# Cross-attention: key squares on ScalarE, tail rows as alternating 64-row tiles behind the total's sums

## The edit

The square of the centred keys is an activation of ScalarE, ahead of the evacuation of the same chunk's values, and no longer a product on GpSimd. In a tail unit, each of the 16 heads has a matmul over 64 rows for the tail's own rows and one over the other 64 rows for the DCA rows, in turn, into two banks; so have the counts of the tail. The counts of `total` are put with the unit before the tail, ahead of the tail's matmuls, and the wait for VectorE's last addition with them.

```diff
                     act.sem_inc(s[stage], PROJ)
+                act.sem_inc(s["ksq"], PROJ)
...
+                def square(i, n):
+                    i, n = at(i, n, PROJ)
+                    act.wait_ge(s["kb"], projected(i, n))
+                    act.wait_ge(s["krd"], projected(i, last_user(n)))
+                    nc.scalar.activation(sq[:, buf(n)], kc[:, buf(n)], ACT.Square).then_inc(s["ksq"], 1)
+
...
                 def first(guarded):
+                    square(0, 0)
                     y_high(0, 2)
                     v_evac(0, 0)
+                    square(0, 1)
                     y_high(0, 3)
                     v_evac(0, 1)
                     seeds(0, [0, 1])
+                    square(0, 2)
                     v_evac(0, 2)
                     y_high(0, 4)
                     k_evac(0, 0)
+                    square(0, 3)
                     v_evac(0, 3)
                     y_high(0, 5)
                     k_evac(0, 1)
@@ -1066,6 +1077,7 @@
                             k_evac(i, turned.pop(0))
                         for j in range(3):
                             if j < len(project):
+                                square(i, project[j])
                                 v_evac(i, project[j])
                             if j < len(turned):
                                 k_evac(i, turned[j])
...
-                def square(i, n):
-                    i, n = at(i, n, PROJ)
-                    pool.wait_ge(s["kb"], projected(i, n))
-                    pool.wait_ge(s["krd"], projected(i, last_user(n)))
-                    nc.gpsimd.tensor_tensor(sq[:, buf(n)], kc[:, buf(n)], kc[:, buf(n)], ALU.mult).then_inc(s["ksq"], 1)
-
                 def chunks(i, group, room):
-                    project, high = projections(group + 2, room), projections(group + 3, room)
-                    for j in range(3):
-                        if j < len(project):
-                            square(i, project[j])
-                        if j < len(high):
-                            y_low(i, high[j])
+                    for n in projections(group + 3, room):
+                        y_low(i, n)
 
                 def first(guarded):
-                    square(0, 0)
-                    y_low(0, 2)
-                    square(0, 1)
-                    y_low(0, 3)
-                    square(0, 2)
-                    y_low(0, 4)
-                    square(0, 3)
-                    y_low(0, 5)
+                    for n in range(2, 6):
+                        y_low(0, n)
                     chunks(0, 0, GR)
 
                 def steps(i, room, guarded):
@@ -1335,27 +1330,49 @@
 
                 def weighted(i, u, latest):
                     half = u // CH
-                    pe.wait_ge(s["ex"], unit(i, u))
-                    pe.wait_ge(s["ve"], projected(i, latest if tail(u) else u))
+                    if not tail(u):
+                        pe.wait_ge(s["ex"], unit(i, u))
+                        pe.wait_ge(s["ve"], projected(i, u))
                     if column(u) == 0:
                         pe.wait_ge(s["oe"], i * 2 + (half + 1))
                     if tail(u):
-                        pe.wait_ge(s[f"vd{half}"], i * 16 + 16)
-                    for n in range(2 if tail(u) else 1):
-                        bank = V_BANK if n else O_BANK
+                        last = weighted_tail(u, half)
+                    else:
                         for k in range(KD):
                             for r in range(4):
                                 h = k // 2 * 8 + r * 2 + k % 2
-                                v = g.v_last[:, half, n, h, :] if tail(u) else g.v[:, (u - half) % VBUFS, h, :]
-                                last = pe.matmul(psum[r * HD:(r + 1) * HD, bank, k * SQ:(k + 1) * SQ], v,
+                                last = pe.matmul(psum[r * HD:(r + 1) * HD, O_BANK, k * SQ:(k + 1) * SQ],
+                                                 g.v[:, (u - half) % VBUFS, h, :],
                                                  probs[:, buf(u), place(h) * SQ:(place(h) + 1) * SQ],
-                                                 start=(k == 0 and (column(u) == 0 or n == 1)), stop=tail(u), skip_group_check=True)
-                    if tail(u):
-                        for n, bank in ((1, V_BANK), (0, O_BANK)):
-                            last = counts(bank, g.counted[:, half * 2 + n], probs[:, buf(u), :], n == 1)
-                        pe.wait_ge(s["pa"], added(i, u - 1))
-                        last = counts(O_BANK, g.counted[:, 4], total[:], True)
+                                                 start=(k == 0 and column(u) == 0), stop=False, skip_group_check=True)
+                    if column(u) == LAST - 1:
+                        tail_ready(i, u + 1, latest)
+                        pe.wait_ge(s["pa"], added(i, u))
+                        last = counts(O_BANK, g.counted[:, 4], total[:], False)
                     last.then_inc(s["pv"], 1)
+
+                def tail_ready(i, u, latest):
+
+                    pe.wait_ge(s["ex"], unit(i, u))
+                    pe.wait_ge(s["ve"], projected(i, latest))
+                    pe.wait_ge(s[f"vd{u // CH}"], i * 16 + 16)
+
+                def weighted_tail(u, half):
+
+                    parts = [(n, slice(first, first + SQ), (O_BANK, V_BANK)[n])
+                             for n, first in enumerate((TAIL_ROWS[half], DCA_ROWS[half]))]
+                    for k in range(KD):
+                        for r in range(4):
+                            h = k // 2 * 8 + r * 2 + k % 2
+                            for n, rows, bank in parts:
+                                pe.matmul(psum[r * HD:(r + 1) * HD, bank, k * SQ:(k + 1) * SQ], g.v_last[rows, half, n, h, :],
+                                          probs[rows, 2, place(h) * SQ:(place(h) + 1) * SQ],
+                                          start=(k == 0 and n == 1), stop=True, skip_group_check=True)
+                    for r in range(4):
+                        for n, rows, bank in parts:
+                            last = pe.matmul(psum[r * HD:(r + 1) * HD, bank, KD * SQ:2 * KD * SQ], g.counted[rows, half * 2 + n],
+                                             heads_in(probs[rows, 2, :], r), start=False, stop=True, skip_group_check=True)
+                    return last
 
                 def counts(bank, rows, src, stop):
 
```

More of the change, by code:

```diff
@@ L1084, in _ @@
             def _(pool):
-                pool.sem_inc(s["ksq"], PROJ)
                 pool.sem_inc(s["ylo"], PROJ + EARLY)
```

## What the kernel has to compute

```python
x = x + xattn(layernorm(x), ctx)            # x: 16 x 64 x 512, ctx: 16 x 1601 x 256
x = x + attn(layernorm(x)); x = x + ffn(layernorm(x))
# xattn, 16 heads of 32:
y_dca, y_main = y[:, -16:], y[:, :-16]
q = ln((x @ Wq + bq) per head)
k = ln((y_main @ Wk + bk) per head); v = y_main @ Wv + bv
k_dca, v_dca = the same from y_dca with Wkv_dca
ctx = softmax(q k' * SCALE) v + softmax(q k_dca' * SCALE) v_dca
return ctx @ Wo + bo
```

## The kernel as it stood

| what | value |
|---|---|
| median of 3 runs | 1425.36 us (1422.78 to 1426.85) |
| the profiled execution | 1422.92 us, span 1421.1 us |
| TensorE busy, of the span | 1320.9 us (93%) |
| VectorE, ScalarE, GpSimd busy | 1016.6 us (72%), 734.4 us (52%), 630.8 us (44%) |
| the same, 420 to 700 us | TensorE 276.4, VectorE 210.3, ScalarE 160.3, GpSimd 143.5 of 280 us |
| squares on GpSimd (L1101) | 200, mean 1466 ns, 293.1 us in all |
| value evacuations on ScalarE, 128x512 (L1010) | 192, mean 587 ns |
| weighted values on TensorE (L1350) | 105.7 us for 6144 records of whole chunks |

### Profiler output for the unedited kernel

One profiled execution on the slowest core, in us unless ns is written; L12 is line 12 of the kernel. 1 busy time (PEld: TensorE's weight loads), 2 busy tenths in 40 slices (PEclk: granted clock), 3 DMA queues, 4 the chain that ended last, 5 costly groups with the idle time before them and its releaser, 6 DMA issues. The chain is left out here.

```text
span 1421.1 us, 42538 instructions
## 1 busy us (share of the span) xinstructions
PE 1320.9 (93%) x16104; PEld 1077.8 (76%) x16104; DVE 1016.6 (72%) x1811; ACT 734.4 (52%) x1335; POOL 630.8 (44%) x554
## 2 busy tenths in 40 slices
PE   6879999999999999999999999999999899974896
PEld 3467888788888878888887888788787677754795
DVE  7847787777777777776777787777767666666764
ACT  2335555555565555565555555555564333334653
POOL 2336454554646454554635454554544312111465
PEclk9989999999999999999999999999999899986999
DMA  7041110210110120111112110210100100006886
GB/s 264 15 169 68 45 32 17 95 30 19 65 51 29 32 90 22 32 40 73 32 31 74 39 32 17 96 32 17 68 27 2 65 1 32 31 36 208 215 186 139
DMA packets 35099, 91.27 MB, mean 64 GB/s; under 512 B 4039, under 2 KB 7626, under 8 KB 33418
## 3 DMA queue, kind: packets, MB, share of 16 engines
q1 hardware_dynamic: 28064, 72.38, 15.3%
q0 software_dynamic: 6432, 16.32, 5.1%
q10 hardware_dynamic: 434, 0.08, 0.0%
HBM read 71.93 MB, written 36.01 MB: 76 GB/s over the span
## 5 line engine op out<-in xcount | busy, mean ns | idle before, releaser
L1101 POOL TENSOR_TENSOR ksq<-kc 128x512 f32<-128x512 f32 x200 | 293.1, 1466 | 409.2 <-DVE kc L1147 405.1
L1010 ACT COPY v_sb<-psum 128x512 f32<-128x512 f32 x192 | 112.6, 587 | 325.8 <-PE psum L106 325.8
L1153 DVE TENSOR_REDUCE kss<-ksq 128x16 f32<-128x512 f32 x200 | 137.2, 686 | 170.9 <-POOL ksq L1101 170.9
L1028 ACT ACTIVATE probs<-psum 128x1024 f32<-128x1024 f32 x208 | 201.2, 1023 | 26.0 <-PE psum L1332 19.1
L1094 POOL TENSOR_TENSOR y_lo<-y_sb,y_hi 128x256 fp32r<-128x256 f32 x190 | 170.6, 898 | 94.1 <-ACT y_hi L983 93.8
L1332 PE MATMUL psum<-qbd,k 64*128 64x128 f32 x3328 | 211.9, 278 | 0.1
L1202 DVE TENSOR_TENSOR total<-total,probs 128x1024 f32<-128x1024 f32 x160 | 204.9, 1281 | 1.4 <-ACT probs L1028 1.2
L1332 PEld LDWEIGHTS psum<-qbd,k 64*128 64x128 f32 x3328 | 193.3, 188 | 14.0 <-issue 6.3
L106 PE MATMUL psum<-wk_hi,y_hi 128*128 128x512 f32 x400 | 176.7, 442 | 14.1 <-issue 8.7
L1147 DVE TENSOR_TENSOR kc<-psum,bk_sb 128x512 f32<-128x512 f32 x200 | 136.7, 684 | 43.0 <-PE psum L106 39.1
L996 ACT ACTIVATE k<-psum,cols_sb 128x512 f32<-128x512 f32 x192 | 150.7, 785 | 21.6 <-PE psum L87 21.6
(11 more groups left out here) (272 smaller groups left out, 2049.8 us busy)
## 6 DMA issues: line engine op xcount, KB each, us to landing
y_sb<-in_y SPq DMA_DIRECT2D x48, 512.0 KB, 3.7
slots_dram<-in_blank SPq DMA_DIRECT2D x9, 2080.0 KB
expert_raw<-in_experts SPq DMA_DIRECT2D x8, 1024.0 KB, 6.9
x_sb<-slots_dram SPq DMA_DIRECT2D x23, 260.0 KB, 3.1
x_sb<-in_x SPq DMA_DIRECT2D x1, 1536.0 KB, 10.2
wq<-in_wq SPq DMA_DIRECT2D x4, 256.0 KB, 5.0
xa_wo<-in_wo SPq DMA_DIRECT2D x1, 1024.0 KB, 12.1
y_tail<-in_y_tail SPq DMA_DIRECT2D x8, 128.0 KB, 21.5
```

What stands on the lines that cost most here:

```text
L1028: nc.scalar.activation(probs[:, buf(u), :], psum[:, bank:bank + 2, :].rearrange("p a n -> p (a n)"), ACT.Exp, scale=SCALE).then_inc(s["ex" ...
L1101: nc.gpsimd.tensor_tensor(sq[:, buf(n)], kc[:, buf(n)], kc[:, buf(n)], ALU.mult).then_inc(s["ksq"], 1)
L1153: nc.vector.tensor_reduce(ss[:, buf(n)], head_view(sq[:, buf(n)]), AX_X, ALU.add).then_inc(s["krd"], 1)
```

## Timing with the edit

The edit saved 1.0% of the run time.

The change took the kernel from 1425.4 to 1410.8 us (medians), a ratio of 0.990 with an interval of 0.988 to 0.991: 14.5 us less. The forecast was 1422 us, 1411 to 1433 us. The profiled execution took 1410.84 us, its span is 1409.0 us.

The account below looks back on a forecast made before the run. TensorE was taken as the limit in cross-attention, about 140 to 1,200 us. A gain of 4 us less a loss of 3 us, plus perhaps 2 us at filling and draining, gave 3 us off: 1,422 us, range 1,411 to 1,433 us.

Parts of the forecast that it names:

- the gain of the key path: Cross-attention, 140 to 980 us: shorter VectorE steps may return half of TensorE's 4.0 and 3.7 us key waits, 4 us.
- one tail stood for all: Tail units: times read in one tail, 667.44 to 669.20 us, gave a loss of 0.2 us per tail, 3 in all.
- the sum: Whole kernel: gain of 4 us, loss of 3 us, perhaps 2 us at filling and draining; 3 us off.
- the order of the tail costs more than its tiles give: Each of 16 tails: 64-row tiles gain 0.6 us, waiting earlier for the total costs 0.8 us.
- The halved counts: Tail's own counts in 64-row tiles should halve, value tiles perhaps not; together 1.2 us for 1.8 us.
- the filling: Filling and draining of the pipeline, where TensorE waits more often: perhaps 2 us gained.

## Review

### Why the prediction was wrong

**The main cause of the gain is that VectorE gets its squares back sooner.** With the squares alone on ScalarE and the tails as they were, the kernel took 1407.9 us for 1425.4 and for 1410.8 with the whole change. VectorE does a chunk's bias, reduction, roots and scaling in one fixed order, and its reduction waits for the square. With GpSimd it stood 170.9 us for the 200 squares, with ScalarE 46.0 us. TensorE waits for the keys at the end of that order. In a steady round of two batches (127.6 us) this took 1.4 us off outside the tails, 11 us in 8 rounds, and 0.6 us off seven of the eight second tails, where the total of the probabilities had come late.

**What the runs bear out of it.** Counted per chunk, squares take of VectorE's order 0.85 us of waiting with GpSimd, 0.69 us of work when VectorE does them itself, 0.22 us of waiting with ScalarE (44.5 us in all there), and 0.93 us with ScalarE when the square stands behind the evacuation of the values. The kernels, all with the old tails, took 1425, 1422, 1408 and 1440 us. The order is that of the times. The size of the last is more than this explains: there ScalarE's seeds and evacuations were late as well, and at three places TensorE's granted clock fell, which cost at most 4.6 us by estimate. How much of the rest is which stays open, and so is the price of a given wait: the order is shown, the size is not. Two rivals fell. Relief of VectorE from the memory traffic of GpSimd's squares: with a product of the same size put back on GpSimd, with no one waiting for it, the kernel kept its 1409 us. Work taken off GpSimd as such: 1440 us with the square at the wrong place of ScalarE's order.

**The step that failed first: the gain of the key path, put at 4 us, was about 11.** The forecast took the waits for keys from the rows of the matmuls (4.0 and 3.7 us in 840 us) and then half of them. The rows of the weight loads had 8.8 us for normalised keys alone in the same stretch, 5 us of which went, and 7.1 us of idle time ahead of the key projections, 3.5 us of which went. Together that is 8.4 us in 840 us, or 1.3 us per round, close to the 1.4 us that two rounds laid side by side show. Matmul rows end late and overlap, and a gap of 0.6 us between two loads is left as 0.2 us there. That the time went from TensorE's waits on VectorE was right; its size was not.

**The second: one tail stood for all.** The forecast read a tail in which the total came in time. Of a round's two tails the second took 3.82 us, not 3.22, in seven of eight rounds, since VectorE's last addition started 0.7 us later there and took 1.57 us for 1.22, beside a subtraction of GpSimd (the loads wait 0.88 us). The squares on ScalarE took this wait away, 0.6 us in seven rounds or 4 us, and the sum had it at nothing. It cancelled what the new order cost: 0.28 us in each of 15 tails, also 4 us.

**What was right: the order of the tail costs more than its tiles give.** The forecast had 0.6 us gained and 0.8 us lost per tail. Measured from the last unit's first value matmul, TensorE starts the totals' counts at 1.65 us where it could at 0.92: 0.73 us lost. A tail takes 3.5 us for 3.22 with the old tails and the same squares, so the tiles gave 0.45. That 0.73 came so close to 0.8 is in part luck: the last addition ended 0.65 us earlier and not 0.45, but the counts start only 0.15 us behind its end, which the forecast had not counted. The tail part alone, without faster squares, made the kernel 17 us slower (1442 us), because the totals' counts, and all of the tail behind them, then start 2.3 and 3.3 us behind the last unit's first value matmul. With the same tiles and the totals' counts put back behind them a tail took 2.89 us and the kernel 1405.2 us.

**The halved counts did not come whole.** In the timeline of the version with the totals' counts last, the tail's values take 0.58 us for 0.89, but its counts 0.71 for 0.87 by the matmuls and for 0.70 by the loads, since the change from 64-row tiles back to 128-row tiles behind them leaves 0.41 us with no load begun. The forecast had values and own counts together at 1.2 us for 1.8; they took 1.29 for 1.76. The whole change has one more such place of 0.41 us per tail than the kernel before. The Trainium skill, page "TensorEngine Tiling (Array Packing)", section "Key Properties", says that a change of tiling mode drains TensorE; the trace agrees, with 0.41 us behind matmuls of 256 columns and 0.09 us behind those of 64.

**The sum as it came.** Outside the tails 11 us off, the tails nothing but for one stall, about 1 us at the filling. The first of the evacuations of a context comes 0.9 us earlier, the last 12.6 us; of these 0.85 us are an "issue" stall in the seventh tail of the kernel before, which every profiled kernel with the totals' counts last has and none with them ahead. The spans differ by 12.1 us, the medians by 14.5; the rest was not followed. The same change once more gave 0.992, with 0.991 to 0.994, and not 0.990.

### What to carry to other kernels

Read the waits of a nearly full TensorE in the rows of its weight loads, and check the sum against two steady rounds laid side by side. Look at several repeats of the place that a change touches before one of them is taken for all. When work moves between engines, what counts is how long the engine that needs it stands in its own fixed order, and that depends as much on the place in the new engine's order as on the speed; keep a wait for a slow partner behind all work that does not need it.

### What was not expected of the hardware

- What a change of TensorE's tile form costs depends on the matmuls ahead of it: 0.41 us between two loads behind matmuls of 256 columns (128x32 to 64x32, 64x32 to 128x32, either to 64x128), 0.09 us behind those of 64 columns (128x32 to 64x32 or to 64x128). Between the tail's counts and the totals' counts of the kernel before, of one form, there was no gap.
- 64-row by 32-column tiles took 0.72 us for 64 records with all of one kind of rows first and 0.58 us in turn with the others; 128-row ones took 0.89 us. Most of the gain did not need the alternation.
- Behind a wait of 1.83 us TensorE came back with a granted clock of 0.55 over the next 3.8 us, the 1.2 GHz level for nearly all of it, with matmuls 0.43 us apart for 0.23. The same wait stood in seven rounds of that kernel, and the clock fell behind two of them. Waits of up to 0.9 us in the kernel before showed no such fall between 140 and 980 us.
